# The transposed one-hot of pass two: a tensor with a scalar operand, or two tensors with one in PSUM

### Which function is being tuned?

```python
h_src = node_features[src]
h_dst = node_features[dst]
msg_in = concatenate([h_src, h_dst, edge_features], axis=-1)      # 128 + 128 + 64
messages = silu(msg_in @ W1 + b1) @ W2 + b2
aggregated = segment_sum(messages, dst, num_segments=num_nodes)
aggregated = aggregated / clip(count, 1.0)[:, None]
gate_in = concatenate([node_features, aggregated], axis=-1)
gate, transform = sigmoid(gate_in @ Wg + bg), tanh(gate_in @ Wt + bt)
updated = gate * node_features + (1.0 - gate) * transform          # then a layer norm
```

### Which lines change?

In pass two the 98 columns of node numbers (`node_id`, float32 in SBUF) are copied once into a free part of PSUM. The transposed one-hot then compares the destinations with the block's column of that copy, broadcast along the 1024 elements, as two tensors. The values written are the same.

```diff
@@ phase_messages @@
         iota_ps = ps[:, 2 * GE:2 * GE + P]
+        node_ps = ps[:, 2 * GE + P:2 * GE + P + BLOCKS]
...
             def one_hot_T(out, k, s):
 
-                return nc.vector.tensor_scalar(out[:, :], dst_all[s % RING][:, :], node_id[:, ds(k)], None, ALU.is_equal)
+                return nc.vector.tensor_tensor(out[:, :], dst_all[s % RING][:, :], node_ps[:, ds(k)].to_broadcast([P, GE]),
+                                               ALU.is_equal)
...
             nc.vector.tensor_copy(iota_ps, iota_row[:, :]).then_inc(iota_ready, 1)
-            dve.wait_ge(iota_ready, 1)
+            nc.vector.tensor_copy(node_ps, node_id[:, :]).then_inc(iota_ready, 1)
+            dve.wait_ge(iota_ready, 2)
```

### Where does the old version spend its time?

The page is one execution under the profiler, slowest core; times in us unless marked ns, Lnnn a source line. Parts: engine busy times, 40 slices in busy tenths (PEclk is TensorE's granted clock), DMA queues, the critical chain, the costliest instruction groups (busy, mean ns, idle before and its releaser), DMA issues. The chain is left out here.

```text
span 8466.5 us, 102442 instructions
## 1 busy us (share of the span) xinstructions
PE 4880.0 (58%) x27788; PEld 4508.4 (53%) x27789; DVE 3338.8 (39%) x8472; ACT 715.3 (8%) x854; POOL 6190.5 (73%) x6354
## 2 busy tenths in 40 slices
PE   5333343444444444444567767777777777777764
PEld 3333333334444444444566666666666677767753
DVE  3223333333333333333533333334344444444459
ACT  1000000000000000000211111111111111111126
POOL 4777777777777777777377777777777777777774
PEclk7556656566666666666788888888888888898986
DMA  4222222222222222222544444444444444444432
GB/s 161 54 55 54 54 54 55 55 54 55 54 55 54 55 55 55 55 54 54 174 132 132 132 132 132 132 131 131 129 132 131 131 129 130 131 131 131 127 85 63
DMA packets 409015, 808.65 MB, mean 96 GB/s; under 512 B 158016, under 2 KB 196928, under 8 KB 406592
## 3 DMA queue, kind: packets, MB, share of 16 engines
q0 software_dynamic: 200704, 411.44, 18.9%
q1 hardware_dynamic: 133456, 336.68, 11.4%
q10 hardware_dynamic: 74352, 56.34, 2.2%
HBM read 759.02 MB, written 44.96 MB: 95 GB/s over the span
## 5 line engine op out<-in xcount | busy, mean ns | idle before, releaser
L673 POOL DMA_INDIRECT mG<-hs,mmeta_sb x3136 | 3024.6, 964 | 983.3 <-issue 951.6
L294 POOL DMA_INDIRECT G<-hr,idx x3136 | 2968.5, 947 | 1007.0 <-issue 935.0
L402 PE MATMUL ps<-G,S 128*128 128x128 f32 x6272 | 1332.3, 399 | 1943.5 <-DMA G<-hr,idx 1941.6
L402 PEld LDWEIGHTS ps<-G,S 128*128 128x128 f32 x6272 | 1255.7, 306 | 2012.4 <-issue 1466.9
L836 PE MATMUL ps<-Hd,ST 128*128 x6272 | 1097.0, 347 | 1049.5 <-DVE ST L739 1048.7
L836 PEld LDWEIGHTS ps<-Hd,ST 128*128 128x128 f32 x6272 | 1007.7, 252 | 1203.1 <-issue 1203.1
L806 DVE TENSOR_TENSOR pre<-ps,mG 128x1024 f32<-128x1024 f32 x392 | 479.9, 1224 | 2048.9 <-DMA mG<-hs,mmeta_sb 1954.1
L345 DVE TENSOR_SCALAR S<-iota_row,rel,w_sb 128x128 f32<-128x128 f32 x3136 | 854.0, 362 | 39.2 <-issue 24.8
L842 PE MATMUL ps<-A,mS 128*128 128x129 f32 x6272 | 854.2, 294 | 5.7 <-ACT A L714 5.7
L842 PEld LDWEIGHTS ps<-A,mS 128*128 128x128 f32 x6272 | 833.7, 213 | 5.9 <-ACT A L714 5.9
L830 PE MATMUL ps<-w1e_sb,ea 128*128 128x256 f32 x3136 | 743.4, 380 | 9.3 <-DMA ea<-in_edges 9.3
(11 more groups left out here) (111 smaller groups left out, 2594.6 us busy)
## 6 DMA issues: line engine op xcount, KB each, us to landing
dst_all<-in_dst_row SPq DMA_DIRECT2D x392, 512.0 KB
ea<-in_edges SPq DMA_DIRECT2D x392, 256.0 KB
G<-hr,idx POOLq DMA_INDIRECT x3136
mG<-hs,mmeta_sb POOLq DMA_INDIRECT x3136
hr<-hr_stage ACTq DMA_DIRECT2D x14, 1344.0 KB, 6.6
xT_sb<-in_xT SPq DMA_DIRECT2D x14, 448.0 KB, 4.6
x_in<-in_x SPq DMA_DIRECT2D x14, 448.0 KB, 5.2
x<-nx_sb ACTq DMA_DIRECT2D x14, 448.0 KB, 4.0
```

Of the source, the lines that this page charges most:

```text
L294: nc.gpsimd.indirect_dma_start(out=G[s % RING][:, u * P:(u + 1) * P], out_offset=None, in_=hr, in_offset=bass.IndirectOffsetOnAxis(ap=idx[ ...
L402: last = nc.tensor.matmul(out, onehot[:, u * P:(u + 1) * P], G[s % RING][:, u * P:(u + 1) * P], start=(u == 0), stop=(u == GROUP - 1))
L673: nc.gpsimd.indirect_dma_start(out=G[s % RING][:, u * P:(u + 1) * P], out_offset=None, in_=hs, in_offset=bass.IndirectOffsetOnAxis(ap=meta ...
```

### What were the times without the change?

| | us |
|---|---|
| median time | 8467.12 |
| time of the profiled execution | 8468.33 |
| its span in the trace | 8466.5 |
| GpSimd busy | 6190.5 (73%) |
| TensorE matmuls busy | 4880.0 (58%) |
| VectorE busy | 3338.8 (39%) |
| ScalarE busy | 715.3 (8%) |

### Faster or slower?

The edit saved 0.66% of the run time.

The changed kernel took 8410.44 us (median of 4 runs, 8406.85 to 8413.15) against 8466.51 us (8464.95 to 8468.14): a ratio of 0.9934, 95% interval 0.9918 to 0.9949, or 56 us less.

The account below looks back on a forecast made before the run. GpSimd's gathers were taken to bound pass two, with VectorE's longer one-hot hidden in idle time. Removing 75 us of lengthened gathers, less 20 us remaining, gains 55 us: 8467 - 55 = 8412 us, range 8395 to 8440 us.

Parts of the forecast that it names:

- What bounds the kernel: Pass two: GpSimd's back-to-back gathers set the time, 4008 us; VectorE, idle about half, matters only by holding GpSimd up.
- The main cause: Pass two: a gather starting 0.14 us after the transposed scalar-operand one-hot takes 1.42 us instead of 0.94, 0.48 us more.
- it seems that in this form it keeps GpSimd off: Transposed one-hot, pass two: its faster scalar-operand form (756 ns) blocks something GpSimd also uses; two-tensor form with PSUM avoids it.
- stretches: Pass-two gathers lengthened beside the one-hot: 3024.6 us busy against 3136 x 0.94 = 2948 us, about 75 us.
- The sum: Whole kernel: 75 us of lengthened gathers less about 20 us remaining gives 55 us gained, 8467 to 8412 us.
- residue: Pass two: gather lengthening left by short scalar operations and the cast, 10 to 25 us, reckoned as 20.
- The other side: Pass two: one-hot's write or memory traffic lengthens gathers whatever the form; 38 us more, about 8505 us; chance of slower 0.03.

### Why was the prediction right, and where a step of it was not?

- **What bounds the kernel.** The prediction took it that GpSimd's gathers set the length of pass two and that VectorE reaches the end only by holding them up. That holds. The pass became 65.5 us shorter from first to last gather, and the gathers' own busy time fell by 65.4 us, while VectorE got 462 ns more to do in each one-hot. VectorE had more room than the prediction said: it was busy 1611 of the 3980 us of pass two, so idle for about 60%, not half.
- **The main cause.** The old one-hot worked in a fast form (756 ns for 1024 elements), with its source and its result in SBUF, and held up gathers that overlapped it: 323 of 3136 gathers lasted over 1.0 us, up to 1.51 us. Of the 66 us that gathers over 0.95 us lost, all but 0.3 us lie in gathers that end 0.118 or 0.815 us after the end of such a one-hot. With the one-hot as two tensors, one of them in PSUM, none lasts over 0.982 us, and 65.4 us of gather time are gone. The Trainium skill, in "SBUF — State Buffer", section "Who interferes with whom", says that `tensor_scalar` in its two-port mode takes a pair of SBUF ports which VectorE shares with GpSimd; the traces show the stalls beside it, of up to 1510 ns in all for a gather, and not the ports. The Trainium skill, in "SBUF — State Buffer", section "A bandwidth-pool intuition that's wrong (but worth ruling out)", has a DMA issued by GpSimd blocked until about 115 ns after the end of the VectorE operation. The trace agrees where the gather began ahead of the operation (0.115 us after its end), while gathers that began inside it ended 0.814 us after it.
- **The step that fell short: "it seems that in this form it keeps GpSimd off".** That the fast form does this holds: added beside the changed one-hot, an operation of that form brought 45.7 us of stretches back. But the prediction gave the whole effect to the form and no part of the gain to the operand in PSUM. It pointed to the add and the other one-hot, two-tensor operations which show no stretched gather; both of those read one operand from PSUM. With the two-tensor form kept and the node numbers read from SBUF, the kernel took 8520.92 us against 8475.15 for the kernel before on that chip, with gathers of 981 ns on average. With the scalar form kept and the scalar moved to PSUM it took 8473.07 us. So the change works by its two parts together: the form leaves the fast mode, and PSUM keeps the second operand out of SBUF. The Trainium skill, in "SBUF — State Buffer", section "Who interferes with whom", also says that an operation with two SBUF inputs contends with a GpSimd instruction that reads SBUF, and the trace agrees: such an operation caught only gathers that began inside it (0.793 us extra), none that began ahead. Its second input was here one column, broadcast; two full tensors in SBUF were not tried.
- **Not the one-hot's place or length.** With the changed one-hot left alone and one fast SBUF operation added before it for each group, the gathers rose from 944 to 958 ns and the kernel took 8453.18 us; with the same operation reading PSUM, 1223 instead of 711 ns long, they stayed at 944 ns and it took 8416.79 us (the kernel before took 8475.15 us on that chip). The extra VectorE work of the second, 0.48 ms of busy time, is not quite free: GpSimd stood idle ahead of its gathers for 994.3 us, against 980.1 us in the changed kernel. The form and the source of the operation weigh more.
- **The sum.** The prediction had 75 us of stretches, less a residue of about 20 us for the small scalar operations and the cast, 55 us. Both terms were off. The stretches, counted from the shortest gathers' 0.94 us, came to 75 us, but undisturbed gathers are a few ns above that (mean 944 ns after, 4 ns x 3136 = 12 us), and 65.4 us went. The residue is near nothing: no gather of pass two is over 0.982 us. That the time fell by 56 us and not by 65 is for the most part another thing: in the traces pass two began 7.6 us later, of which 4.0 us are longer gathers of pass one (2972.5 against 2968.5 us busy). Nothing in the change is seen to act there, and the cause was not tried. So it is partly luck that 55 us came so close to the measured 56.
- **The other side.** The prediction's way to a slower kernel was that a longer one-hot stretches more whatever its form. With both operands in SBUF this is what came, and with more than the 38 us that the prediction gave it: a longer operation, 3076.7 - 3024.6 = 52.1 us more in the gathers than before the change, and 46 us more in the time. In the changed kernel it did not come, because one operand sits in PSUM.
- **A run that missed its size.** The fast operation added beside the changed one-hot brought back 45.7 us of gather time where 53 us were expected by count of operations (392 of 489), and the kernel took 8453.18 us, not the expected 8463 us. The operation is shorter than the old one-hot (711 against 756 ns), and a gather that began inside it lost 0.201 us on average against 0.307. How much is stalled depends on where in the operation the gathers happen to begin.

### What carries over to other kernels?

Where GpSimd issues indirect DMAs back to back and sets the time, look at the maximum of their durations, not only at the mean, and lay the long ones beside what VectorE runs at that moment. A VectorE operation off the critical path is then judged by its form and by how many of its inputs lie in SBUF, not by its length alone: a slower one (1218 ns instead of 756) that takes one operand from PSUM was the better choice here by 56 us. Do not take half of it: the slower form with both operands in SBUF was worse than either (8520.92 us, where the kernel before took 8475.15 us), and the fast form with its scalar in PSUM gained nothing (8473.07 us).

### What did the runs show of the hardware that was not expected?

- A two-tensor operation with both inputs in SBUF stalls an indirect DMA's issue on GpSimd too, and here for longer than the fast scalar form: 0.793 against 0.307 us for a gather that begins inside it, 981 against 964 ns over all gathers. In both a gather begun inside ends about 0.815 us after the operation; the two-tensor form is the longer one, 1223 against 756 ns. It catches fewer gathers, 203 against 323 over 1.0 us.
- A gather looks open to this only at two moments of its 0.94 us. Caught at the first, it ends 0.81 us after the VectorE operation, caught at the second, 0.12 us after it; one that began 0.08 us before the fast one-hot took 0.95 us.
- An operation of the fast form lost its speed, and its effect on the gathers, when its source was read from PSUM (1223 against 711 ns; its access pattern changed too), but not when only its scalar was (762 against 756 ns, gathers of 965 against 964 ns).
